# A mixture-of-experts kernel: VectorE's copy of a tile's output moves ahead of a subtraction, and the first phase's one-hots are split between VectorE and GpSimd

### What is the reference?

```python
x = x + layernorm(attention(layernorm(x), w))   # 16 heads of 8 channels; queries = keys = y, values = all 128 channels
x = x + layernorm(ffn(layernorm(x)))

def ffn(x):
    h = x + layer_norm(x, g1, b1) @ attn_w.T
    t = layer_norm(h, g2, b2)                    # 4096 tokens
    top_vals, top_idx = top_k(t @ gate_w.T, 2)   # 2 of 8 experts for each token
    rw = softmax(top_vals)
    # an expert: silu(t @ gate.T) * (t @ up.T) @ down.T, 512 inner channels
    return h + sum(rw[k] * expert[top_idx[k]](t) for k in range(2))
```

### What was edited?

In the tile pipeline, VectorE's step copies `y_sb` (tile -1) before it subtracts `rows_lo` (tile +4), where it was the other way round. The one-hots of phase 0 were 28 times three GpSimd operations. Now VectorE makes the tile one-hots of all 14 blocks at a time (two operations), GpSimd multiplies them by block and row number (four operations), GpSimd makes 14 slot one-hots, one at a time, and VectorE the other 14 in two operations. The steps of routing on VectorE around them shift by up to three slots.

```diff
--- before.py
+++ after.py
@@ -350,6 +350,9 @@
         window_ready = sem("window_ready")
         ranks_psum = sem("ranks_psum")
         ranks_copied = sem("ranks_copied")
+        first_tile_hot = sem("first_tile_hot")
+        first_slot_hot = sem("first_slot_hot")
+        first_block_ids = sem("first_block_ids")
         hot_all_ready = sem("hot_all_ready")
         ids_all_psum = sem("ids_all_psum")
         ids_copied = sem("ids_copied")
@@ -693,14 +696,24 @@
                     pool.memset(pair_sums[i][:], 0.0).then_inc(picked_cleared, 1)
                 pool.memset(tile_e_pad[:], 0.0).then_inc(picked_cleared, 1)
 
-            def one_hots(choices):
-
-                for c in choices:
-                    k, n = c // SIZE[0], c % SIZE[0]
-                    col, first = slot_col[0][:, k, n:n + 1], slot_tile[0][:, k, n:n + 1]
-                    pool.tensor_scalar(slot_hot_all[:, c, :], slot_no[:], col, None, ALU.is_equal)
-                    pool.tensor_scalar(tile_ids_all[:, c, 0, :], tile_row[:, 0:TILES[0]], first, float(c + 1), ALU.is_equal, ALU.mult)
-                    pool.tensor_scalar(tile_ids_all[:, c, 1, :], tile_row[:, 0:TILES[0]], first, row_no[:], ALU.is_equal, ALU.mult
+            def first_ids():
+
+                for k in range(TOPK):
+                    choices = slice(k * SIZE[0], (k + 1) * SIZE[0])
+                    pool.wait_ge(first_tile_hot, k + 1)
+                    pool.tensor_tensor(tile_ids_all[:, choices, 0, :], tile_ids_all[:, choices, 1, :],
+                                       choice_block[:, choices].unsqueeze(2).to_broadcast([P, SIZE[0], TILES[0]]), ALU.mult
+                                       ).then_inc(first_block_ids, 1)
+                for k in range(TOPK):
+                    choices = slice(k * SIZE[0], (k + 1) * SIZE[0])
+                    pool.wait_ge(first_block_ids, k + 1)
+                    pool.tensor_scalar(tile_ids_all[:, choices, 1, :], tile_ids_all[:, choices, 1, :], row_no[:], None, ALU.mult
+                                       ).then_inc(hot_all_ready, 1)
+
+            def first_one_hots():
+
+                for n in range(SIZE[0]):
+                    pool.tensor_scalar(slot_hot_all[:, n, :], slot_no[:], slot_col[0][:, 0, n:n + 1], None, ALU.is_equal
                                        ).then_inc(hot_all_ready, 1)
 
             def iteration(it, low):
@@ -715,13 +728,13 @@
                 if low == ITERS - 1:
                     pool.wait_ge(const_ready, CONSTS)
                     pool.wait_ge(slots_ready, 1)
-                    one_hots(range(0, 8))
+                    first_ids()
                 if (m := item(it, low, 6)) is not None:
                     row_root("gate", gate_step, N_GATE * m + 3, gate_root, 2 * m)
                 if (m := item(it, low, 4)) is not None:
                     row_root("res", res_step, N_RES * m + 3, res_root, 4 * m)
                 if low == ITERS - 1:
-                    one_hots(range(8, 18))
+                    first_one_hots()
                 if (m := item(it, low, 4)) is not None:
                     row_root("res", res_step, N_RES * m + 7, res_root, 4 * m + 2)
                 if 0 <= (n := 2 * (it - GU_FIRST) + 2) < NGU:
@@ -731,7 +744,6 @@
                 iteration(it, it)
 
 
-            one_hots(range(18, TOPK * SIZE[0]))
             root(TAIL_ROOTS[0], NB)
 
             pool.wait_ge(zn_stored, 16 * SPLIT // RB)
@@ -890,7 +902,8 @@
             def id_products():
 
                 pe.wait_ge(exp_done, 16 * ITERS)
-                pe.wait_ge(hot_all_ready, TOPK * SIZE[0])
+                pe.wait_ge(hot_all_ready, TOPK + SIZE[0])
+                pe.wait_ge(first_slot_hot, 2)
                 for c in range(TOPK * SIZE[0]):
                     last = pe.matmul(ps_ids[0], slot_hot_all[:, c, :], tile_ids_all[:, c].rearrange("p a j -> p (a j)"),
                                      start=(c == 0), stop=(c == TOPK * SIZE[0] - 1))
@@ -1506,10 +1519,29 @@
                 if r == 22:
                     make_slots(0, 4)
                     make_slots(0, 5)
-                if 24 <= r < 27:
-                    tile_experts(0, r - 24)
-                if 28 <= r < 31:
-                    make_pack(0, r - 28)
+                if r == 23:
+                    dve.wait_ge(slots_ready, 1)
+                    for k in range(TOPK):
+                        dve.tensor_tensor(tile_ids_all[:, k * SIZE[0]:(k + 1) * SIZE[0], 1, :],
+                                          tile_row[:, 0:TILES[0]].unsqueeze(1).to_broadcast([P, SIZE[0], TILES[0]]),
+                                          slot_tile[0][:, k, :].unsqueeze(2).to_broadcast([P, SIZE[0], TILES[0]]), ALU.is_equal
+                                          ).then_inc(first_tile_hot, 1)
+                if r == 26:
+                    tile_experts(0, 0)
+                if r == 27:
+                    tile_experts(0, 1)
+                if r == 29:
+                    tile_experts(0, 2)
+                    make_pack(0, 0)
+                if r == 30:
+                    make_pack(0, 1)
+                    make_pack(0, 2)
+                if r in (31, 35):
+                    first, half = SIZE[0] // 2 * (r == 35), SIZE[0] // 2
+                    dve.tensor_tensor(slot_hot_all[:, SIZE[0] + first:SIZE[0] + first + half, :],
+                                      slot_no[:].unsqueeze(1).to_broadcast([P, half, P]),
+                                      slot_col[0][:, 1, first:first + half].unsqueeze(2).to_broadcast([P, half, P]), ALU.is_equal
+                                      ).then_inc(first_slot_hot, 1)
 
             def iteration(it, low):
                 for slot in range(2 * GROUPS):
@@ -1694,12 +1726,6 @@
                     dve.wait_ge(silu_ready, j + 1)
                     need(dve, inner_psum, j - 1)
                     dve.tensor_tensor(inner[s % 2], silu_g[s % 2], ps_gu[s % 2][:, 1, :], ALU.mult).then_inc(inner_ready, 1)
-                if t := tile(it, u, LOOK):
-                    i, s, j = t
-                    dve.wait_ge(rows_t_ready, 2 * j + 2)
-
-                    need(dve, gu_psum, j - UNROLL + 1)
-                    dve.tensor_tensor(rows_lo[s], rows_t[s], rows_hi[s], ALU.subtract).then_inc(rows_lo_ready, 1)
                 if t := tile(it, u, -1):
                     i, s, j = t
                     dve.wait_ge(y_psum, j + 1)
@@ -1707,6 +1733,12 @@
                     if (now := step_no(it, u)) is not None:
                         beside_y(now)
                     dve.tensor_copy(y_sb[s], ps_y).then_inc(y_ready, 1)
+                if t := tile(it, u, LOOK):
+                    i, s, j = t
+                    dve.wait_ge(rows_t_ready, 2 * j + 2)
+
+                    need(dve, gu_psum, j - UNROLL + 1)
+                    dve.tensor_tensor(rows_lo[s], rows_t[s], rows_hi[s], ALU.subtract).then_inc(rows_lo_ready, 1)
                 if (now := step_no(it, u)) is not None:
                     side_rows(now)
                     route_second(now)
```

### Where does the old version spend its time?

The page is one execution under the profiler, slowest core; times in us unless marked ns, Lnnn a source line. Parts: engine busy times, 40 slices in busy tenths (PEclk is TensorE's granted clock), DMA queues, the critical chain, the costliest instruction groups (busy, mean ns, idle before and its releaser), DMA issues.

```text
span 1472.3 us, 22467 instructions
## 1 busy us (share of the span) xinstructions
PE 1268.5 (86%) x6901; PEld 978.3 (66%) x6902; DVE 1103.7 (75%) x2059; ACT 1110.5 (75%) x1033; POOL 389.3 (26%) x457
## 2 busy tenths in 40 slices
PE   2899999999999999999999999999377777666660
PEld 1577777777777777777777777777356666555550
DVE  6988888889999999999999999998363353222228
ACT  5899999999999999999999999999043344443335
POOL 6300000002111021111111000059754344444434
PEclk9999999999999999999999999999789999999995
DMA  7411122322324243241333312112401111100115
GB/s 172 144 30 29 29 44 41 85 38 51 65 49 92 52 110 58 45 102 33 73 82 78 71 26 41 33 29 102 195 22 40 35 30 31 31 29 29 30 38 156
DMA packets 54277, 90.89 MB, mean 62 GB/s; under 512 B 12800, under 2 KB 33408, under 8 KB 52800
## 3 DMA queue, kind: packets, MB, share of 16 engines
q1 hardware_dynamic: 49216, 79.80, 23.5%
q0 software_dynamic: 4992, 10.23, 2.6%
HBM read 34.54 MB, written 20.84 MB: 38 GB/s over the span
## 4 chain that ended last, share of the span: by engine, by line
PE 76%; DVE 6%; POOL 6%; issue 5%; ACT 4%; DMA 1%; ACTq 0%; DVEq 0%; SPq 0%; POOLq 0%
PE ps_acc L818 32%; PE ps_acc L825 14%; PE ps_s L1035 7%; PE ps_acc L839 7%; PE ps_s L794 7%; PE ps_acc L1015 6%; ACT rows_hi L1194 2%; POOL slot_hot_all L701 2%; POOL tile_ids_all L703 2%; POOL tile_ids_all L702 1%; DVE y_sb L1709 1%; DVE e_lo L1545 1%; DVE acc L1244 1%; DVE e_hi L1533 1%; PE ps_acc L1045 1%
## 5 line engine op out<-in xcount | busy, mean ns | idle before, releaser
L1545 DVE TENSOR_TENSOR e_lo<-e_full,e_hi 128x2048 fp32r<-128x2048 f32 x256 | 593.4, 2318 | 59.6 <-ACT e_hi L1138 55.1
L1130 ACT ACTIVATE e_full<-ps_s 128x2048 f32<-128x2048 f32 x256 | 482.1, 1883 | 68.8 <-PE ps_s L794 58.4
L818 PE MATMUL ps_acc<-e_hi,val_hi 128*128 128x512 f32 x1024 | 431.9, 422 | 0.0
L818 PE MATMUL ps_acc<-e_hi,val_lo 128*128 128x512 f32 x1024 | 403.8, 394 | 0.0
L1138 ACT ACTIVATE e_hi<-e_full 128x1536 fp32r<-128x1536 f32 x256 | 381.1, 1489 | 8.5
L825 PE MATMUL ps_acc<-e_lo,val_hi 128*128 128x512 f32 x1024 | 275.1, 390 | 0.0
L818 PEld LDWEIGHTS ps_acc<-e_hi,val_hi 128*128 128x128 f32 x1024 | 193.1, 189 | 91.7 <-issue 56.0
L825 PEld LDWEIGHTS ps_acc<-e_lo,val_hi 128*128 128x128 f32 x1024 | 192.9, 188 | 41.8
L818 PEld LDWEIGHTS ps_acc<-e_hi,val_lo 128*128 128x128 f32 x1024 | 193.9, 189 | 33.6
L1702 DVE TENSOR_TENSOR rows_lo<-rows_t,rows_hi 128x128 fp32r<-128x128 f32 x78 | 22.8, 292 | 220.1 <-ACT rows_hi L1194 219.9
L1194 ACT ACTIVATE rows_t<-ps_acc,ln_sb 128x128 f32<-128x128 f32 x78 | 35.7, 458 | 193.3 <-PE ps_acc L1045 193.2
(11 more groups left out here) (200 smaller groups left out, 1256.4 us busy)
## 6 DMA issues: line engine op xcount, KB each, us to landing
stack_l<-xt SPq DMA_DIRECT2D x256, 64.0 KB, 2.4
stack_r<-xt SPq DMA_DIRECT2D x256, 64.0 KB, 2.5
gu_chunk<-gu_w SPq DMA_DIRECT2D x16, 256.0 KB, 3.7
gu_dram<-gu_chunk_hi SPq DMA_DIRECT2D x16, 256.0 KB, 2.8
gu_dram<-gu_chunk_lo SPq DMA_DIRECT2D x16, 256.0 KB, 3.0
gu_hi<-gu_dram SPq DMA_DIRECT2D x4, 1024.0 KB, 6.0
val_hi<-xn_dram SPq DMA_DIRECT2D x6, 512.0 KB, 3.6
val_lo<-xn_dram SPq DMA_DIRECT2D x6, 512.0 KB, 5.4
```

Of the source, the lines that this page charges most:

```text
L818: pe.matmul(ps_acc[half][:, head, :], v[par][:, s, :], e_hi[k % RING][:, u, :], start=(i == 0 and head not in begun), stop=False)
L1130: act.activation(e_full[:, k % 2], ps_s[:], ACT.Exp, scale=SCALE).then_inc(exp_done, 1)
L1545: dve.tensor_tensor(lo[:], full, hi[:], ALU.subtract).then_inc(split_done, 1)
```

### How fast was the old version?

| | |
|---|---|
| median of 3 executions | 1474.08 us (1472.6 to 1474.51) |
| profiled execution, its time | 1474.0 us |
| its span | 1472.3 us |
| busy: TensorE, VectorE, ScalarE, GpSimd | 1268.5, 1103.7, 1110.5, 389.3 us |
| mean granted TensorE clock | 0.974 |

### What was expected?

The prediction took TensorE to bound the time in both places, the tile loop and the end of attention. Its sum was 1474 - 77 (loop) - 12 (end of attention, after VectorE's extra) = 1385 us, range 1368 to 1416 us.

### What happened to the run time?

The edit saved 8.1% of the run time.

| | before | after |
|---|---|---|
| median of the timed executions | 1473.34 us (4 runs) | 1353.88 us (4 runs: 1352.07 to 1355.01) |
| ratio, 95% interval | | 0.9188 [0.9172, 0.9204] |
| span of the profiled execution | 1472.3 us | 1351.7 us |
| busy TensorE / VectorE / GpSimd | 1268.5 / 1103.7 / 389.3 us | 1249.9 / 1110.1 / 343.2 us |
| mean granted TensorE clock | 0.974 | 0.980 |

The kernel is 8.1% faster.

A forecast was written before the change was run, and what follows sets the result against it.

The forecast's parts named there:

- the ring: Tile loop: TensorE waits 1.14 us for VectorE's copy, queued behind the low-part subtraction, which waits for ScalarE's high part after TensorE's last operation.
- the loop's term: Tile loop: of 93.3 us TensorE idle ahead of the down products, about 77 us come back.
- 0.2 us per tile: Tile loop: 16 us of the idle time left for issue and for steps that carry routing.
- the slack: Tile loop: ScalarE's silu and VectorE's inner, left of the ring, have over 1 us to spare at a 3.2 us step.
- the end of attention: TensorE's 19.2 us wait for GpSimd's last one-hot goes; 12 us gained, since work hidden under it still has to come.
- VectorE's extra work: End of attention: some 3 us of wide one-hot work added to VectorE in a stage where it is almost full.
- a slower kernel, 1480 us: Wide one-hots delay attention's last groups and the copy; waiting for down products, it delays subtraction and norms; slower, chance 0.02.
- a step of 3.7 us: Tile loop: another ring, gather and scatter on GpSimd or TensorE register work, holds the step; about 1415 us, no separate chance.

### Why the prediction missed its range

**Main cause.** The kernel went from 1473.34 to 1353.88 us, and most of that is one wait in the tile loop. Before, in 71 of 78 steps, TensorE waited for VectorE to empty the one PSUM bank of down products. VectorE could have done so early, but in its program a subtraction stood ahead, whose input ScalarE makes only after TensorE's last operation of the step. With the copy moved first and nothing else changed, the kernel took 1370.53 us instead of 1474.38, a gain of 103.9 us. With the old order and a second bank for down products from step 36 on it took 1408.94 us, with the step falling from 4.4 to 2.82 us exactly where the bank comes in. The new one-hots alone gave 1456.65 us, a gain of 17.7 us.

**Right: the ring and where it closes.** The prediction said that TensorE, ScalarE's high part and VectorE's subtraction and copy form a ring, and that the rest of it has slack. Of 93.3 us of idle time ahead of the down products 1.0 us is left, and in the loop TensorE is busy 110.00 of 110 us. The profile put 17.0 of the 93.3 us down to ScalarE's `inner_t` and not to the copy. They too went when the copy alone was moved.

**Wrong: the size of the loop's term, 77 us for 103.4.** This is the step that took the miss. It began from the idle time, 93.3 us, and took 0.2 us per tile, 16 us, off for issue and for steps with routing. Two things were wrong with it.

- Of the 16 us only some 5 were needed. The waits ahead of the down products fell by 92.3 us, and other waits in the loop grew by only some 5 us with the copy moved and nothing else: the idle time ahead of the transposes of `inner` went from 1.6 to 4.7 us, ahead of those of the gathered rows from 2.3 to 4.4 us.
- Idle time isn't all that a wait costs here. A group of products that starts after a wait can't overlap with the end of the one before it. In the chain of the kernel before, the eight down products of a tile count 1.15 us after a wait (first row) and 0.89 us near the end (second row), where they began 0.17 us before the transposes ahead of them were over:

```profile
1302.68 1.15 PE ps_acc L1015 x8
...
1422.02 0.89 PE ps_acc L1015 x8
```

With the copy moved and nothing else, TensorE's busy time fell from 1268.5 to 1252.6 us, 15.9 us, at the same 6901 products. From 1250 to 1420 us the kernel before had 117.14 us busy in 170; at about 4.48 us a step (1253.53 to 1343.12 us are 20 steps) that is 3.09 us busy a step, where the new loop needs 2.82 us in all.

Together: 92.3 + 15.9 - 5 is 103 us, and 103.4 are measured. Counted between the first gate product and the last tile alone, for the same kernel, TensorE's idle time fell from 103.2 to 15.9 us and its busy time from 252.6 to 236.4 us. The prediction judged the slack against a step of 3.2 us. That carries the same error, since 3.09 us are the busy rows of a step that holds a wait (1298.45 to 1301.54 us) as they stand. The slack held even at 2.82 us: TensorE waited for VectorE's `inner` 3.5 us in all. The Trainium skill, in Perfetto Trace Analysis, section "Identifying the Most-Contended Engine", warns that for TensorE "matmul busy % (`TensorMatrix` occupancy) is not a good measure of how close you are to roofline", because pipelined instructions look smaller in the trace. The two traces agree with that rule: with the copy moved, busy product time fell by 15.9 us with no product taken away, while the weight loads' busy time moved only from 978.3 to 974.1 us.

**Wrong by a little: the end of attention, 12 us for 17.0.** The direction was right: GpSimd now ends its last one-hot at 1023.5 us and `id_products` starts 19.2 us earlier. Of this the prediction let 7 us be taken back by work that had been hidden under the wait; 2.2 us were.

The expert weights are loaded as attention frees its buffers, and the first gate product waits for all of them. Before, all but their last part had landed by 1046 us, while TensorE still waited for GpSimd. Now the transfers' rate is the limit from 1030 to 1047 us. Two stretches of the moved bytes in 40 equal slices (GB/s), the first row of before from 1020 to 1070 us, the second of after from 1029 to 1050 us:

```profile
GB/s 0 7 0 0 0 0 0 170 413 433 433 426 419 406 446 400 413 419 419 216 20 0 0 0 0 0 0 0 0 0 0 0 0 138 203 400 311 10 0 0
```

```profile
GB/s 234 109 343 453 437 421 421 468 374 406 546 375 406 437 406 343 468 437 406 421 359 453 374 453 437 406 406 453 468 336 437 398 429 390 382 297 63 39 23 0
```

Before, there is a hole of 15 us between 1046 and 1061 us: the last part of the down weights could be loaded only after the last group of attention, which stood behind the wait. After, the load runs through without a hole. Its last part, in the chain of after:

```profile
1039.80 10.54 DMA down_sb<-down_w
```

It ends 0.3 us ahead of the first gate product, and TensorE is put down as waiting 1.8 us for it. So without the weights the start could have come at most 1.8 us earlier. The gathered rows were late as well: from the start of the first gather to TensorE's transposes of its rows it is 6.90 us (1040.25 to 1047.15), where before it was 4.72 us (1059.48 to 1064.20). They now travel while the weights load at full rate. Whether that is what slows them, and that the weights alone hold the start, was not tried by itself; both are read from the order of ends. One part became shorter: the 28 id products took 1.79 us before, right behind the 19.2 us wait, at a granted clock of 0.50 (the level of 1.2 GHz), and take 1.11 us now, right behind attention's products, at 1.00 (2.4 GHz).

**Right: VectorE's extra work is harmless.** The prediction put it at some 3 us. The two operations of 128x896 took 1.09 us each and the two of 128x490 0.65 us each, 3.5 us, and `id_products` still came 19.2 us earlier.

**Not seen: either rival.** One was a slower kernel, 1480 us, in which the copy waits for late down products and holds up the subtraction. VectorE's waits for them are four in all, 7.7 us. The other was a step of 3.7 us, held by gather, scatter or register work. It did not come either: at 2.82 us a step GpSimd is busy 80.87 of 110 us and TensorE has no issue gap in the loop.

### What carries over to other kernels?

Where an engine empties a buffer that TensorE waits for, look at what stands ahead of the copy in that engine's program and what that waits for in its turn. If it waits for TensorE's latest work, the queue has closed a ring; moving the copy ahead, or a second bank, opens it, and one of the two is enough. To size the gain, don't stop at the idle time: take the start-to-start time of the operations between two waits where they run without one, or add the overlap that each wait breaks (here 0.2 us a step on top of 1.2). And a long wait that is removed uncovers the next end in the list, here a load that the wait itself had been holding back.

### What did the runs show of the hardware?

- GpSimd's time for one operation is not one number. The slot one-hot, 128x128 in float32, took 0.61 us on GpSimd when VectorE was idle, and up to 2.87 us in the last attention iteration, where VectorE spends 60% of the time on subtractions of 128x2048 elements. After the change, 14 of them took 20.4 us there, 1.48 us each in the mean, 0.60 us the shortest and 3.48 us the longest. Of the 28 before, five took 2.5 to 2.9 us, a little more than one of those subtractions (2.3 us). The Trainium skill, in Trainium Architecture — The Big Picture, section "What this means for kernel authors", says that the port pair shared by VectorE and GpSimd is taken as an exclusive lock and isn't shared in bandwidth. These five lengths fit that; the longest of after, 3.48 us, is more than one subtraction. No run here took the subtractions away.
- Loads of expert weights into SBUF, 1 and 2 MB each, ran at about 420 GB/s for 17 us on this one core. The Trainium skill, in DMA: Bandwidth & Descriptors, section "Where 436 GB/s comes from", puts the ceiling of the SBUF ports at 435 GB/s, says that for HBM to SBUF a limit near 358 GB/s binds, and calls its own 425 GB/s for 16 MB near the port's rate. The plateau here lies with the 425 and above the 358; the measurement decides.
